# First layer of a two-layer transformer on 8 cores: scale rows interleaved, picks built by VectorE, two weight units ahead of the heads, packs one step ahead

## Chip, cores and metric

The kernel runs on the 8 cores of one Trainium2 chip. The time is the device time of the slowest core, in microseconds (us). Engines are named as in the profile: PE is TensorE's matmul, DVE is VectorE, ACT is ScalarE, POOL is GpSimd, SP is SyncE, which issues the DMAs.

## What is computed

Two layers on x (4 sequences, 512 positions, 256 features). Each normalises x, computes attention s and a feed-forward g from it, and adds s * silu(g). The change is in the first layer alone:

```python
def _L0_attn_ref(x, Wq, Wk, Wv, Wo, bo):        # 16 heads of 16
    q = (x @ Wq.T).reshape(b, t, H, HD).transpose(0, 2, 1, 3)
    ...
    scores = jnp.einsum('bhid,bhjd->bhij', q, k) / np.sqrt(HD)
    scores = jnp.where(causal[None, None], scores, -jnp.inf)
    attn = jax.nn.softmax(scores, axis=-1)
    out = jnp.einsum('bhij,bhjd->bhid', attn, v)
    return out.transpose(0, 2, 1, 3).reshape(b, t, d) @ Wo.T + bo

def _L0_ffn_ref(x, gate_W_packed, gate_scales, up_W_packed, ...):
    Wg = dequant_nvfp4(gate_W_packed, gate_scales)   # 2048 x 256, 4-bit codes, a scale per 32
    Wu = dequant_nvfp4(up_W_packed, up_scales)
    Wd = dequant_nvfp4(down_W_packed, down_scales)   # 256 x 2048
    gate, up = xt @ Wg.T, xt @ Wu.T
    gelu = jnp.tanh(0.7978845608028654 * (gate + 0.044715 * gate ** 3)) * gate * 0.5 + gate * 0.5
    return (gelu * up) @ Wd.T
```

The second layer has attention with 16 heads of 128 and a mixture of experts.

## The kernel before

Two cores share a sequence; in the first layer each does all of it. A float32 factor is carried as two 16-bit parts, high and low, and a product of two such factors is three matmuls (`split_product`, line 86), six for a 256-long sum.

**Start.** DVE, ACT and POOL normalise x and split it (`LayerNorm`, lines 93 to 193; the low part is L173), in two halves; PE turns them and runs filling matmuls (L577) before and behind. Then come the projections of q and k (four "chunks") and of the values. PE spreads a chunk's rows over heads with "picks", 0/1 matrices made from the identity (`stack_tile`, L717); ACT and DVE bring the eight tiles to SBUF.

**Heads.** For a head PE makes the scores (`maxima_scores`, L598) in three banks, DVE takes the negated row maxima (L961), and after every fourth head DVE splits these (L970, L972), PE turns them, ACT copies them out and SP writes them into rows of q. PE then makes the scores again, keys first, with the maxima taken off (`key_scores`, L624, L630); ACT takes the exponentials (L889) and the high part of the probabilities (L407), POOL the low part (L566), and PE multiplies by the values (`weighted`, L650). Heads 0 to 3 have their maxima taken ahead of the loop, with three of the projections between them.

**Weights.** The feed-forward's weights come in six units (`UNITS`): unit u is half the columns of gate, up or down (u = 0, 1, 2 the first halves, 3, 4, 5 the second). For a unit SP loads the codes, ACT packs their bytes (`unit_pack`, L819), DVE makes the f16 bits of both nibbles (`unit_bits`, L949 to L952), and four products of 128x1024 (`unit_weights`, L378) multiply each nibble by the high and the low scale. POOL does unit 0's products, DVE all others. The scales are loaded once (`each`), scaled and split by ACT and POOL, written to HBM as two tensors of rows, and read back for each unit by two spread DMAs that repeat each row over 16 partitions.

**Steps.** A loop over s = 0 to 18, unrolled and written for each engine by hand, sets the order. Step s has head h = s - 1 and feed-forward chunk f = s - 2: PE runs the key scores of h, the gate product of f (`hidden(0, f)`), the maxima's scores of head s + 4, the up product, `weighted(h - 1)` and the down product of f - 1, one behind the other. Where h is a multiple of 4 the key scores come behind the gate product (`late`). ACT squares the gate (L900), DVE goes on (L1057, "gate instruction"; L1071, L1079), with a tanh on ACT (L920) between, and POOL takes the low part of the hidden values (L395). `late_units` puts unit 2 into step 1 and units 3, 4, 5 into steps 4, 6, 8: bits and the first nibble's products at the step's end, the second nibble's at the end of the next. ACT packs unit 3 in step 2, unit 4 in step 5, unit 5 in step 7.

An instruction waits on semaphores that count the results of other engines; each engine takes its instructions in the order written.

## Time and profile before

| what | value |
|---|---|
| runs | 356.57, 357.72, 358.05 us; median 357.72 |
| profiled execution | 356.25 us, span of its slowest core (core 2) 354.5 us |
| spans of the eight cores | 349.6 to 354.5 us |
| busy in the span | PE 300.2 us (85%), DVE 277.6 (78%), ACT 199.2 (56%), POOL 179.7 (51%) |
| first layer | until about 170 us; the edited stretch is 0 to about 110 us |

Times in the trace are us from the start of core 2's span. In a timeline row the first number is the start and the second the time until the last of the row's instructions ended; what stands in brackets is how long the engine had been idle and what released it. PEclk is the clock that the chip granted to TensorE, as a share of 2.4 GHz.

### The profile page before, as it was taken

How to read it: one execution, taken by the hardware profiler on the slowest of the kernel's cores; microseconds unless marked ns; L12 is line 12 of the kernel's file. 1: busy time of each engine (PE TensorE's matmuls, PEld its weight loads, DVE VectorE, ACT ScalarE, POOL GpSimd, SP SyncE). 2: the span in 40 equal slices, each digit the busy share in tenths (PEclk: the TensorE clock that was granted, in tenths of full speed). 3: DMA queues.
4: the chain of work that ended last, by engine and by line, in shares of the span. 5: the costliest groups of instructions: out<-in, count | busy, mean ns of one | idle time of the engine just before them, and what ended most of it. 6: DMA issues, size and time to landing. Idle time of an engine off the chain costs nothing. (4 is left out here: it accounts for less than half of the span.)

```text
span 354.5 us, 6911 instructions; the slowest of 8 cores (349.6 to 354.5 us)
## 1 busy us (share of the span) xinstructions
PE 300.2 (85%) x2565; PEld 201.6 (57%) x2565; DVE 277.6 (78%) x632; ACT 199.2 (56%) x354; POOL 179.7 (51%) x119
## 2 busy tenths in 40 slices
PE   6697729899879879999887998787999769888994
PEld 2244205445445446565555776565868667777883
DVE  5859896999999756889677778899787825879764
ACT  4446834577546666755675676454787715454431
POOL 8564205546546546641456547354568653657100
PEclk9698968999999999999998999899899998999999
DMA  6482396000003012210278765457498990550000
GB/s 180 132 186 82 111 225 186 15 4 2 1 0 119 2 63 61 78 45 2 66 165 193 121 185 118 99 121 176 129 183 198 176 220 0 187 177 18 2 0 30
DMA packets 41157, 35.95 MB, mean 101 GB/s; under 512 B 27938, under 2 KB 35620, under 8 KB 41124
## 3 DMA queue, kind: packets, MB, share of 16 engines
q1 hardware_dynamic: 41124, 35.51, 40.8%
q8 instruction: 20, 0.33, 0.4%
q14 instruction: 13, 0.11, 0.1%
HBM read 27.94 MB, written 1.25 MB: 82 GB/s over the span
## 5 line engine op out<-in xcount | busy, mean ns | idle before, releaser
L566 POOL TENSOR_TENSOR b_pT<-b_ex,b_pT 128x1280 f16<-128x1280 f32 x16 | 42.1, 2632 | 26.8 <-ACT b_pT L407 26.8
L86 PE MATMUL bank<-s_xT,b_wffn 128*128 128x512 f16 x192 | 47.6, 388 | 5.0 <-DVE b_g L1071 5.0
L1224 POOL TENSOR_TENSOR s_w<-s_stage_pieces,s_w 128x1600 f16<-128x1600 f32 (+2 forms) x13 | 39.6, 3049 | 17.7 <-ACT s_w L1215 17.0
L1340 POOL TENSOR_TENSOR a_pn<-a_ex,a_pn 128x768 f16<-128x768 f32 x16 | 26.4, 1649 | 39.9 <-DVE a_pn L1602 30.5
L889 ACT ACTIVATE b_ex<-bank 128x512 f32<-128x512 f32 (+1 forms) x48 | 21.8, 526 | 32.5 <-PE bank L630 32.5
L395 POOL TENSOR_TENSOR b_hT<-b_gp,b_hT 128x512 f16<-128x512 f32 x15 | 20.4, 1362 | 35.4 <-ACT b_hT L895 35.4
L86 PE MATMUL bank<-s_xo,s_w 128*128 128x256 f16 x300 | 36.4, 278 | 0.0
L86 PE MATMUL bank<-a_pt,a_vv 128*128 128x256 f16 (+1 forms) x192 | 19.9, 258 | 14.7 <-DVE a_at L1608 6.8
L86 PEld LDWEIGHTS bank<-s_xo,s_w 128*128 128x128 f16 x300 | 30.0, 100 | 4.0
L86 PEld LDWEIGHTS bank<-s_xT,b_wffn 128*128 128x128 f16 x192 | 17.0, 99 | 24.6 <-DVE b_g L1071 6.3
L961 DVE CUSTOM_DVE_ANT_0 b_masked<-bank,b_causal 128x512 bf16<-128x512 f32 (+1 forms) x64 | 27.4, 484 | 3.2 <-PE bank L598 3.2
L1513 ACT ACTIVATE a_ex<-a_ex,a_nbias 128x512 f32<-128x512 f32 (+1 forms) x32 | 19.6, 614 | 16.5 <-DVE a_nbias L1588 16.2
L86 PE MATMUL bank<-s_wv,s_xT 128*128 128x128 f16 x384 | 27.2, 234 | 0.0
L86 PEld LDWEIGHTS bank<-a_pt,a_vv 128*128 128x128 f16 x192 | 16.4, 102 | 18.3 <-DVE a_at L1608 11.0
L86 PE MATMUL bank<-b_wdown,b_hT 128*128 128x256 f16 x192 | 23.6, 273 | 2.6 <-POOL b_hT L395 2.3
L86 PEld LDWEIGHTS bank<-s_wv,s_xT 128*128 128x128 f16 x384 | 25.3, 106 | 0.2
L86 PE MATMUL bank<-s_xT,s_wqk 128*128 128x512 f16 x96 | 23.5, 381 | 0.8 <-PEq L427 0.8
L1215 ACT ACTIVATE s_w<-s_stage_pieces 128x1600 f16<-128x1600 f32 (+2 forms) x13 | 18.6, 1427 | 6.4 <-DMA s_stage_pieces<-in_w 6.4
L86 PE MATMUL bank<-s_w,m_hT 128*128 128x256 f16 x150 | 18.4, 273 | 3.8 <-DVE m_hT L1808 3.7
L598 PE MATMUL bank<-b_ks,b_qs 48*128 48x512 f16 (+1 forms) x64 | 12.6, 307 | 10.1 <-DVE b_nm L961 7.8
L86 PEld LDWEIGHTS bank<-b_wdown,b_hT 128*128 128x128 f16 x192 | 17.5, 98 | 5.7 <-POOL b_hT L395 3.5
L577 PE MATMUL bank<-s_zeros 128*128 128x512 f16 x55 | 16.7, 469 | 3.3 <-POOL b_causal_t L531 3.3
(228 smaller groups left out, 691.1 us busy)
## 6 DMA issues: line engine op xcount, KB each, us to landing
s_stage_pieces<-in_w SPq DMA_DIRECT2D x8, 800.0 KB, 4.6
fp_codes<-in_codes SPq DMA_DIRECT2D x6, 512.0 KB, 9.8
s_stage_pieces<-in_w SPq DMA_DIRECT2D x4, 768.0 KB, 5.3
b_stage<-in_wqk SPq DMA_DIRECT2D x4, 512.0 KB, 3.6
s_stage_pieces<-in_wo SPq DMA_DIRECT2D x4, 512.0 KB, 4.6
s_stage_pieces<-in_wqk SPq DMA_DIRECT2D x4, 512.0 KB, 5.0
fp_scale_hi<-scale_rows_hi SPq DMA_DIRECT2D x6, 256.0 KB
fp_scale_lo<-scale_rows_lo SPq DMA_DIRECT2D x6, 256.0 KB
```

Source lines behind the costliest of these rows:

```text
L86: mm = pe.matmul(out, lhs[c][a], rhs[c][b], start=start and c == 0 and i == 0, stop=stop and c == n - 1 and i == 2, skip_group_check=True)
L395: eng.tensor_tensor(hT[:, s % 2, 1, :], gp[:, :], hT[:, s % 2, 0, :], ALU.subtract).then_inc(h_lo, 1)
L566: pool.tensor_tensor(pT[:, h % 2, 1, :], ex[:, h % 2, :], pT[:, h % 2, 0, :], ALU.subtract).then_inc(p_lo, 1)
L577: pe.matmul(bank[:, :].rearrange("p (a q) -> p a q", a=NT), zeros[:, :], zeros4, start=True, stop=True, skip_group_check=True)
L598: mm = pe.matmul(X[b][:, col:col + w], q[:, i * P:(i + 1) * P], k[:, 0:w], start=True, stop=True, skip_group_check=True)
L889: act.activation(ex[:, h % 2, c0:c1], X[b][:, 0:c1 - c0], ACT.Exp).then_inc(exp_done, 1)
L961: ins = dve.tensor_tensor_reduce(out=masked[:, b * T + col:b * T + col + w], in0=X[b][:, col:col + w], in1=causal[:, T - w:T], scale=-1.0, ...
L1215: act.activation(hi, full, ACT.Copy).then_inc(self.hi_done, 1)
L1224: eng.tensor_tensor(lo, full, hi, ALU.subtract).then_inc(self.lo_done, 1)
L1340: pool.tensor_tensor(pn[:, n % 2, 1, :], ex[:, n % 2, :], pn[:, n % 2, 0, :], ALU.subtract).then_inc(pn_lo, 1)
L1513: act.activation(s, s, ACT.Exp, bias=nbias[:, n % 2, i:i + 1], scale=-1.0, accum_out=rsum[:, n % 2, i:i + 1]).then_inc(exp_done, 1)
```

## The change

Scales: high and low rows of 128 alternate in one HBM tensor and one SBUF tile, one DMA writes them and one DMA per unit spreads them. Products: one instruction takes both nibbles (128x2048), reading the scale's rows twice; unit 0 on POOL keeps four of 128x1024. Picks: DVE builds them at its start, POOL no longer. POOL's low parts of the projection weights wait for the norm's second half. Order: the scales are loaded between x's halves and converted ahead of ACT's half of the norm; value tiles stand singly between the first heads and chunk 3's projection behind them; unit 1's products stand ahead of the loop; the gate product of chunk 0 moves to step 1; unit 2's bits stand in step 1, its products in step 2; units 3, 4, 5 have bits in steps 4, 6, 8 and all products at the end of steps 5, 7, 9, and ACT packs them in steps 3, 5, 7. The copies of wo and bo and `own` come later on ACT.

```diff
-        self.scales = [[sb(f"scale_{n}{m}", [P, MLP], dt) for m in range(3)] for n, dt in (("hi", BF16), ("lo", F16))]
+        self.scales = [sb(f"scale{m}", [P, 2, HALF0 // P, 2, P], U16) for m in range(3)]
...
-        QKV = [("chunk", 0, O_), ("chunk", 2, FB1_), ("chunk", 1, GB_), ("chunk", 3, UB_),
-               ("values", 0, FB0_), ("values", 1, O_)]
+        QKV = [("chunk", 0, O_), ("chunk", 2, FB1_), ("chunk", 1, GB_), ("values", 0, FB0_), ("values", 1, O_),
+               ("chunk", 3, UB_)]
...
+        def unit_weights(eng, u, nibbles):
...
+            n = nibbles.stop - nibbles.start
+            for a, dt in enumerate((BF16, F16)):
+                code = fp4.code[:, nibbles, :].bitcast(F16)
+                scale = fp4.scales[m][:, half:half + 1, :, a, :].bitcast(dt)
+                if m < 2:
+                    eng.tensor_tensor(wffn[m][:, a, nibbles, cols].rearrange("p b (s n) -> p b s n", n=P),
+                                      code.rearrange("p b (s n) -> p b s n", n=P),
+                                      scale.broadcast_to([P, n, HALF0 // P, P]), ALU.mult).then_inc(w_done, 1)
...
-            return {1: [2], 4: [3], 6: [4], 8: [5]}.get(s, [])
+            return {4: [3], 6: [4], 8: [5]}.get(s, [])
...
+                    if j:
+                        sp.dma_start(fp4.each[:, :, :], A["scales"].rearrange("p (m n) -> p m n", m=3)).then_inc(each_loaded, 16)
...
-                    for a in range(2):
-                        src = rows[a][m][:, cols].rearrange("g (r n) -> g r n", r=1).broadcast_to([GROUPS, SPREAD, HALF0])
-                        sp.dma_start(fp4.scales[a][m][:, cols], src).then_inc(scales_loaded[u % LOADS], 16)
+                    w = 2 * HALF0
+                    src = rows[m, :, half].rearrange("g s a n -> g (s a n)").rearrange("g (r n) -> g r n", r=1)
+                    sp.dma_start(fp4.scales[m][:, half].rearrange("p s a n -> p (s a n)"),
+                                 src.broadcast_to([GROUPS, SPREAD, w])).then_inc(scales_loaded[u % LOADS], 16)
...
-                pool.memset(pick[:, :, :, :, :, :], 0.0).then_inc(picks_made, 1)
-                pool.wait_ge(picks_made, 1)
-                by_head = ident[:, :].rearrange("p (h d) -> p h d", d=HD0)
-                for qk, a, slot in ((0, 0, 0), (0, 1, 1), (0, 0, 2), (1, 0, 0), (1, 0, 1), (1, 1, 2)):
-                    pool.tensor_copy(pick[:, qk, a, :, slot, :], by_head).then_inc(picks_made, 1)
...
+                    pool.wait_ge(ln.lo_ready[1], 1)
...
                 for h in range(LEAD):
                     maxima_scores(h)
-                    if h == 1:
-                        pe.wait_ge(qkvo_lo, 2)
-                    if h < 3:
-                        projection(3 + h)
+                    value_tile(h)
                 maxima_rows(0)
-                for i in range(4, 8):
+                projection(5)
+                for i in range(4, 7):
                     stack_tile(i)
...
-                    if 0 <= f < NCH0:
+                    if 0 < f < NCH0:
                         hidden(0, f)
...
                     if s == 1:
-                        pe.wait_ge(tile_on_act, 6)
+                        hidden(0, 0)
+                        stack_tile(7)
+                        pe.wait_ge(tile_on_act, 5)
...
                     if j == 0:
+                        act.wait_ge(each_loaded, 16)
+                        act.activation(fp4.each[:, :, :], fp4.each[:, :, :], ACT.Copy, scale=CODE_SCALE).then_inc(each_split[0], 1)
+                        act.wait_ge(each_split[0], 1)
+                        act.activation(fp4.each_hi, fp4.each[:, :, :], ACT.Copy).then_inc(each_split[0], 1)
                         ln.scalar_parts(act, 0)
...
-                    for u in late_units(s - 1):
-                        if u + 1 < len(UNITS):
-                            unit_pack(u + 1)
+                    for u in late_units(s + 1):
+                        unit_pack(u)
...
+                dve.memset(pick[:, :, :, :, :, :], 0.0).then_inc(picks_made, 1)
+                dve.wait_ge(picks_made, 1)
...
                 unit_bits(1)
+                projected_lo(5)
+                unit_weights(dve, 1, slice(0, 2))
...
                     if s == 1:
-                        for nib in range(2):
-                            unit_weights(dve, 1, nib)
...
+                        unit_bits(2)
...
+                    if s == 2:
+                        unit_weights(dve, 2, slice(0, 2))
                     for u in late_units(s - 1):
-                        unit_weights(dve, u, 1)
+                        unit_weights(dve, u, slice(0, 2))
                     for u in late_units(s):
                         unit_bits(u)
-                        unit_weights(dve, u, 0)
```

Two places show what moves. The first is DVE between the maxima of head 4 and those of head 5 (`L961` before and `L974` after are maxima). Before, from the last of head 4's on:

```order
L961 ISA b_nm 128x1
L378 TENSOR_TENSOR b_wffn<-fp_code,fp_scale_hi 128x1024
L378 TENSOR_TENSOR b_wffn<-fp_code,fp_scale_lo 128x1024
L378 TENSOR_TENSOR b_wffn<-fp_code,fp_scale_hi 128x1024
L378 TENSOR_TENSOR b_wffn<-fp_code,fp_scale_lo 128x1024
L949 TENSOR_SCALAR fp_code<-fp_packed 128x1024
L950 TENSOR_SCALAR fp_sign<-fp_packed 128x1024
L949 TENSOR_SCALAR fp_code<-fp_packed 128x1024
L950 TENSOR_SCALAR fp_sign<-fp_packed 128x1024
L952 TENSOR_TENSOR fp_code<-fp_code,fp_sign 128x2048
L378 TENSOR_TENSOR b_wdown<-fp_code,fp_scale_hi 128x4x256
L378 TENSOR_TENSOR b_wdown<-fp_code,fp_scale_lo 128x4x256
```

And in the changed kernel, at the same place:

```order
L974 ISA b_nm 128x1
L1085 SCALAR_TENSOR_TENSOR b_g<-b_g,bank 128x512
L962 TENSOR_SCALAR fp_code<-fp_packed 128x1024
L963 TENSOR_SCALAR fp_sign<-fp_packed 128x1024
L962 TENSOR_SCALAR fp_code<-fp_packed 128x1024
L963 TENSOR_SCALAR fp_sign<-fp_packed 128x1024
L965 TENSOR_TENSOR fp_code<-fp_code,fp_sign 128x2048
L974 ISA b_masked,b_nm<-bank,b_causal 128x512
```

Six products have left this place: unit 1's stand ahead of head 4's maxima, unit 2's behind those of head 6. The gate instruction of chunk 0 stands in front of the bits.

The second is DVE at the end of step 4 and of step 5, unit 3. Before, from chunk 2's last gate instruction to chunk 3's first:

```order
L1079 SCALAR_TENSOR_TENSOR b_gp<-b_g,bank 128x512
L949 TENSOR_SCALAR fp_code<-fp_packed 128x1024
L950 TENSOR_SCALAR fp_sign<-fp_packed 128x1024
L949 TENSOR_SCALAR fp_code<-fp_packed 128x1024
L950 TENSOR_SCALAR fp_sign<-fp_packed 128x1024
L952 TENSOR_TENSOR fp_code<-fp_code,fp_sign 128x2048
L378 TENSOR_TENSOR b_wffn<-fp_code,fp_scale_hi 128x1024
L378 TENSOR_TENSOR b_wffn<-fp_code,fp_scale_lo 128x1024
L1057 SCALAR_TENSOR_TENSOR b_g<-b_g,bank 128x512
```

In the changed kernel the bits end step 4, and both products end step 5:

```order
L1100 SCALAR_TENSOR_TENSOR b_gp<-b_g,bank 128x512
L962 TENSOR_SCALAR fp_code<-fp_packed 128x1024
L963 TENSOR_SCALAR fp_sign<-fp_packed 128x1024
L962 TENSOR_SCALAR fp_code<-fp_packed 128x1024
L963 TENSOR_SCALAR fp_sign<-fp_packed 128x1024
L965 TENSOR_TENSOR fp_code<-fp_code,fp_sign 128x2048
L1076 SCALAR_TENSOR_TENSOR b_g<-b_g,bank 128x512
```

and, behind the output of heads 2 and 3 in step 5:

```order
L998 RECIPROCAL b_orec<-bank 128x8
L999 COPY b_osum<-bank 128x128
L1003 TENSOR_TENSOR b_osum<-b_osum,bank 128x128
L1006 TENSOR_TENSOR b_o<-b_osum,b_orec 128x4x32
L377 TENSOR_TENSOR b_wffn<-fp_code,fp_scale 128x2x1024 x2
L1076 SCALAR_TENSOR_TENSOR b_g<-b_g,bank 128x512
```

Two products of 128x1024 are gone from the end of step 4, and the end of step 5 has two of 128x2x1024 where it had two of 128x1024. Units 4 and 5 repeat this in steps 6 to 9.

## Rows read from the trace of the kernel before

**Rows 1.** Cores: us from the first to the last instruction, mean granted TensorE clock.

```profile
core 2: 354.5 us, clock 0.950
```

**Rows 2.** Timeline, PE: start us, us, what, xcount [idle before <-what ended it].

```profile
13.61 1.04 PE L192 MATMUL bank<-s_ident,b_xn_parts 128*128 128x128 f16 x8 [2.71 <-DVE b_xn_parts L173]
...
17.43 4.76 PE L86 MATMUL bank<-s_xT,b_wqkv 128*128 128x512 f16 x18
```

**Rows 3.** Timeline, DVE, layer norm at the start.

```profile
6.14 1.87 DVE L162 TENSOR_SCALAR b_hT<-s_x,mv_ln,rstd_ln 128x256 f32<-128x256 f32 x2
...
9.02 0.77 DVE L173 TENSOR_TENSOR b_xn_parts<-b_hT,b_xn_parts 128x512 f16<-128x512 f32 x1
...
10.96 2.60 DVE L173 TENSOR_TENSOR b_xn_parts<-b_hT,b_xn_parts 128x512 f16<-128x512 f32 x1
```

**Rows 4.** Timeline, POOL, the same stretch.

```profile
5.72 1.79 POOL L541 MEMSET b_pick<- 128x2048 f16 x1
...
10.88 2.13 POOL L552 TENSOR_TENSOR b_wqkv<-b_ex,b_wqkv 128x1024 f16<-128x1024 f32 x1 [0.31 <-ACT b_wqkv L835]
```

**Rows 5.** Timeline, DVE, first maxima of head 0 and of head 1.

```profile
24.39 0.69 DVE L961 CUSTOM_DVE_ANT_0 b_masked<-bank,b_causal 128x512 bf16<-128x512 f32 x1 [1.05 <-PE bank L598]
...
26.44 0.69 DVE L961 CUSTOM_DVE_ANT_0 b_masked<-bank,b_causal 128x512 bf16<-128x512 f32 x1 [0.32 <-PE bank L598]
```

**Rows 6.** Timeline, PE, between the scores of heads 0 and 1.

```profile
24.61 1.47 PE L86 MATMUL bank<-s_xT,b_wqkv 128*128 128x512 f16 x6
```

**Rows 7.** Timeline, DVE, from head 4's maxima to head 5's.

```profile
38.91 0.69 DVE L961 CUSTOM_DVE_ANT_0 b_masked<-bank,b_causal 128x512 bf16<-128x512 f32 x1 [1.20 <-PE bank L598]
...
40.56 3.10 DVE L378 TENSOR_TENSOR b_wffn<-fp_code,fp_scale_hi 128x1024 f16<-128x1024 f16 x1
...
45.58 0.43 DVE L949 TENSOR_SCALAR fp_code<-fp_packed 128x1024 uint16<-128x1024 uint16 x1
...
47.05 1.22 DVE L952 TENSOR_TENSOR fp_code<-fp_code,fp_sign 128x2048 uint16<-128x2048 uint16 x1
...
50.11 0.68 DVE L961 CUSTOM_DVE_ANT_0 b_masked<-bank,b_causal 128x512 bf16<-128x512 f32 x1
```

**Rows 8.** Timeline, POOL, low part of head 0's probabilities.

```profile
40.50 2.62 POOL L566 TENSOR_TENSOR b_pT<-b_ex,b_pT 128x1280 f16<-128x1280 f32 x1 [9.81 <-ACT b_pT L407]
```

**Rows 9.** Timeline, PE, steps 1 to 3.

```profile
51.06 1.31 PE L598 MATMUL bank<-b_ks,b_qs 48*128 48x512 f16 x4 [7.80 <-DVE b_nm L961]
52.30 2.74 PE L86 MATMUL bank<-s_xT,b_wffn 128*128 128x512 f16 x6
```

**Rows 10.** Windows: busy us (instructions) of each engine, PEclk, DMA share, GB/s.

```profile
52.00:54.00 2.00, 2.00 (x8) 0.61 (x6) 2.00 (x9) 1.11 (x2) 1.33 (x1) 0.50 0.84 195
59.30:116.00 56.70, 50.97 (x451) 28.35 (x450) 53.57 (x138) 35.21 (x61) 31.87 (x17) 1.00 0.10 32
```

**Rows 11.** Timeline, ACT, step 5.

```profile
73.99 0.61 ACT L900 ACTIVATE b_g<-bank 128x512 f32<-128x512 f32 x1
```

**Rows 12.** Timeline, DVE, steps 3 to 6.

```profile
59.29 0.69 DVE L1057 SCALAR_TENSOR_TENSOR b_g<-b_g,bank 128x512 f32<-128x512 f32 x1 [2.32 <-ACT b_g L900]
...
61.66 1.49 DVE L970 TENSOR_SCALAR b_nmp<-b_nm 128x16 f16<-128x16 f32 x1
...
74.63 0.69 DVE L1057 SCALAR_TENSOR_TENSOR b_g<-b_g,bank 128x512 f32<-128x512 f32 x1
...
79.56 0.68 DVE L378 TENSOR_TENSOR b_wffn<-fp_code,fp_scale_hi 128x1024 f16<-128x1024 f16 x1
...
80.76 0.68 DVE L1057 SCALAR_TENSOR_TENSOR b_g<-b_g,bank 128x512 f32<-128x512 f32 x1
```

**Rows 13.** Timeline, POOL, step 6.

```profile
80.14 1.73 POOL L395 TENSOR_TENSOR b_hT<-b_gp,b_hT 128x512 f16<-128x512 f32 x1 [0.74 <-ACT b_hT L895]
```

**Rows 14.** Timeline, PE, steps 6 and 7.

```profile
81.93 1.49 PE L86 MATMUL bank<-b_wdown,b_hT 128*128 128x256 f16 x12
...
84.22 1.46 PE L86 MATMUL bank<-s_xT,b_wffn 128*128 128x512 f16 x6
```

149 lines of the change are left out of this document (77 added, 72 removed).

## The prediction

> **What bounds the kernel now.** I read the cores first: core 2 is the slowest, with a span of 354.5 us in an execution of 356.25 us [rows 1]. The sum is made against this execution, 1.5 us under the median of the runs shown (357.72), and its difference is carried over to the median. About 0.5%, 1.8 us, is what a measurement of this kernel can tell from no change.
>
> The chain of waits that ended last covers only the last 5 us, in the second layer, and says nothing on the edited stretch. So I followed the first layer's timeline engine by engine. Three things are to be seen.
>
> First, the layer norm's second half. VectorE's last subtraction takes 2.60 us and ends at 13.56, though its sister on the same shape took 0.77 [rows 3]: POOL's subtraction runs from 10.88 to 13.01 at the same time [rows 4]. VectorE's first normalising pair took 1.87 us beside POOL's memset of the picks (5.72 to 7.51). Where both engines work on SBUF alone, one waits for the other. PE turns the result at 13.61, fills, and starts projecting at 17.43 [rows 2].
>
> Second, heads 0 to 3. VectorE starts a head's maxima every 2.05 us (24.39 to 26.44), and 0.32 of it is a wait for PE [rows 5]; PE has a projection of 1.47 us between two heads [rows 6].
>
> Third, the hole. From head 4 to head 5 VectorE takes 11.2 us (38.91 to 50.11): unit 1's first product takes 3.10 us because POOL is at head 0's low part (40.50 to 43.12) [rows 7, 8]; then come three more products, unit 2's bits (45.58 to 48.27) and two of its products. PE waits 7.80 us of that and then has six matmuls in 2.74 us [rows 9], at a granted clock of 0.50, the lower level of 1.2 GHz [rows 10]; at the upper level such six take 1.47 [rows 6].
>
> After that VectorE sets the pace: it is busy for 53.6 of the 56.7 us from 59.3 on [rows 10]. Steps 5 and 9 are special, since their key scores come behind the gate product. VectorE can't start step 5 before ScalarE's square ends at 74.60 [rows 11], and it starts at 74.63 without having been idle [rows 12]: unit 3's bits and two products fill that wait exactly.
>
> **The change, part by part.**
> *Start.* The picks leave POOL (the memset alone is 1.79 us), so that its low part of the scales can start when ScalarE is done. VectorE's normalising loses a stall of 1.1 us, and POOL's weight subtraction now waits for the norm, which removes a stall of 1.8 us at 10.96. Against this, ScalarE converts the scales (about 1 us) ahead of its half of the norm, and VectorE, which waits for ScalarE, starts the norm's second half near 8.2. The low part ends near 11.3 instead of 13.56: **-2.2**. Bounds: -0.5 if POOL's memsets hold VectorE's six copies of the picks, since a memset did hold VectorE at 6.14 [rows 3, 4]; -2.7 if nothing does. I take a value near the latter, as the copies are short. PE's filling behind the turn is a fixed number of matmuls, so projecting moves with it [rows 2].
>
> *Heads 0 to 3.* Between two heads PE now has one value tile, six matmuls of 256 columns, half of the 1.47 us [rows 6]. The wait of a third of a microsecond goes, three times: **-1.0**. The front leads by 3.2.
>
> *Before head 4.* This lead is partly spent. Chunk 3's projection (1.47) now stands behind the heads, so does ScalarE's table load, and VectorE has unit 1's two products to do as well. One over both nibbles is costed by the nearest row, the same engine's 128x2048 instruction of 1.22 us [rows 7]: 2.4 for two. Head 4's maxima start near 37.7 instead of 38.9; 1.2 of the 3.2 are left.
>
> *The hole.* From head 4 to head 5 VectorE then has the maxima (1.65), the step's first gate instruction (0.6), a wait of 0.8 until POOL's low part of head 0 ends near 40.8, and unit 2's bits (2.7): head 5 at 43.4, **-6.7**. But the last of the bits waits for the four before it, at 42.3, and POOL's low part of head 1 arrives at 42.3 to 42.4. If it gets in, VectorE waits its 2.6 us [rows 8]: head 5 at 45.9, **-4.2**. That is a race within 0.1 us, and the slowest of eight cores counts.
>
> *Step 3.* Unit 2's products (2.4) lie in VectorE's wait of 2.32 us before 59.29 [rows 12] and cost next to nothing; without that wait, 2.4. ScalarE packs unit 3 in step 3, ahead of head 2's probabilities, which brings POOL's low part 0.9 later against VectorE. VectorE's cast of the maxima, held 1.3 us today (61.66 took 1.49), is then held some 2.3. The lead at the end of step 3 is 3.4 with the slip in the hole; without it 7.6, as PE would be spared the lower clock too. I take the middle, **-5.5**, the front's gain included.
>
> *Steps 4 to 10.* A unit's four products, split over two steps, become two longer ones in the later step. In step 4 this frees 1.2 us that only filled the wait for the square; in step 5 it adds 1.2 where VectorE sets the pace: 79.56 to 80.76 [rows 12] becomes 79.56 to 82.0. Steps 8 and 9 are the same. POOL's low part of the hidden layer comes at 80.14 [rows 13], within the first product. Either it waits for both, and PE's down product, now at 81.93 [rows 14], waits 1.2; or it gets between them, and VectorE waits 1.15. Followed through: step 6 starts 1.2 later, step 6's own product moved out gives 0.75 back, in step 7 the cast of the maxima meets POOL's low part (+1.8), step 9 brings 1.2, less what PE's slack takes (0.9 from the down product's end to the next gate product at 84.22, of it 0.6 free). In all **+3.1**. Bounds: +0.5 (slack takes most, no meeting) and +4.7 (POOL between the products each time). I take a value nearer the upper end, since today's rows fit without a gap.
>
> *Without cost.* One spread DMA per unit in place of two: the queue's issues are off the path, and unit 1's scales are wanted only near 35. The scales' DMA ahead of x's second half: VectorE's wait for ScalarE covers it. The copies of wo and own: in ScalarE's idle time. If the spreads came late, VectorE would wait ahead of head 4, a microsecond for each late one.
>
> The sum is -5.5 + 3.1 = **-2.4 us**: 356.25 becomes 353.85, and the median 357.7 becomes **355.3 us**.
>
> **A rule weighed.** A product of 128x2048 on plain rows takes 1.22 us [rows 7]; the changed ones read the scale's rows twice and in pieces of 128, for which there is no row. The Trainium skill (Vector Engine (DVE) Microarchitecture Reference, 5.1 Performance modes) says that two 16-bit sources keep two elements per cycle when a row is read again, while one element read again and again falls to one. By the first half of that rule the sum stands; by the second the products would go as in rival 3.
>
> **Rivals.**
> 1. *The lead is given back whole.* POOL slips into the hole (lead 3.4) and steps 4 to 10 cost 3.1: 357.4. For it: VectorE's 53.6 of 56.7 busy us [rows 10], where moved work can't vanish. Against it: the slip must hit the slow core. Chance 0.24, no change.
> 2. *Slower.* The regrouped products cost their upper bound: POOL gets between the two in steps 5, 7 and 9 and delays each following gate (+4.7), and the picks on VectorE hold the start, so that 2.1 of lead reach step 3. That is +2.6: 360.3. It decides as soon as the give-back exceeds the lead by 1.8. For it: 80.14 falls within the first product. Against it: the rows show no POOL instruction that got between two VectorE instructions without a semaphore between them. Chance 0.14.
> 3. *Half rate.* If the scale operand costs the rate, a product goes as the 512-column f32 instruction does (0.69, some 0.6 apart [rows 12]), thus 2.4 instead of 1.2 us. Six of them are on the path in steps 5, 7 and 9: +7, in sum +4.6, 362.3. Chance 0.06.
> 4. *More.* No slip and little give-back (0.5 to 2.5): -5 to -7, so about 351.5. For it: the slip is a race. Chance 0.16.
>
> **How the numbers follow.** The forecast, 353.5 to 357, has 0.40; four fifths of it are faster by over 1.8. With rival 4 that makes faster 0.48. The rest of it and rival 1 make no change 0.32, rivals 2 and 3 slower 0.20. The range is 350.5 to 360.3: it leaves out rival 3 and the ends of rivals 2 and 4, together under 0.2.
>
> **What would show it.** Right: VectorE's last norm subtraction at 0.8 us and ending near 11.3; heads 1.7 us apart; head 5's maxima 4 to 7 us before 50.11, and PE's 7.80 under 6; VectorE idle over 1 us ahead of the gate instruction in steps 5 and 9; a larger lead at step 3 than at step 11. Wrong: products of 2.4 us; a norm that ends after 13; a compute engine that waits for scales or codes; a lead that stays the same from step 3 on.

## The result: slower by 1.1%

| | before | after |
|---|---|---|
| median of 7 runs | 357.02 us | 360.96 us |
| lowest and highest | 355.99 and 358.22 | 359.06 and 362.45 |
| profiled execution, span of its slowest core | 356.25, 354.5 (core 2) | 360.89, 359.2 (core 4) |

The ratio is 1.0109, 95% interval 1.0067 to 1.015: some 3.9 us slower, where 2.4 us faster was forecast. Ratios here and below compare only runs in which both halves of the chip ran alike.

First the cores of the profiled execution after.

```profile
core: us from the first to the last instruction, mean granted TensorE clock
core 0: 351.6 us, clock 0.959
...
core 4: 359.2 us, clock 0.939
...
core 7: 352.1 us, clock 0.949
```

The eight lie 7.6 us apart; before it was 4.9 (349.6 to 354.5). So from here on each stage is read on all eight cores of each profiled execution, and a number without a core is the median of the eight. The second layer takes 177 to 182 us in both kernels, differing from core to core; the median core's loss is made ahead of it. "Lead" is by how much the changed kernel is earlier.

| stage (us from the start) | before | after | lead |
|---|---|---|---|
| VectorE's last low part of the norm ends | 13.4 | 13.0 | 0.4 |
| maxima of head 0 begin | 24.3 | 23.0 | 1.3 |
| maxima of head 4 | 38.8 | 38.5 | 0.3 |
| maxima of head 5 | 50.0 | 46.9 | 3.1 |
| gated product of chunk 0 (L1079, after: L1100) | 55.0 | 51.9 | 3.1 |
| gated product of chunk 3 | 78.0 | 77.0 | 1.0 |
| gated product of chunk 9 | 121.2 | 123.4 | -2.2 |
| second layer's first projection | 172.4 | 174.6 | -2.2 |
| the same, slowest core | 173.0 | 179.0 | -6.0 |
| half-clock time between 28 and 126 us | 13.7 | 25.6 | |

The last row adds up the windows of 2 us in which the granted clock was below 1.00, each with its share at the lower level (1.2 GHz).

A VectorE instruction is called held where it takes longer than the same one takes with GpSimd at rest, and GpSimd is at work beside it. Its row then starts when it could have begun and contains the wait. "Cast" is each of the two instructions of 128x16 that split the maxima, "pair" the two products of 128x2048 of a unit, "OR" the last of the bits instructions (128x2048).

These are the rows of the timeline of core 4 after that answer to [rows 3, 4, 7, 8, 9, 12, 13]:

```profile
7.57 0.75 DVE L140 BATCH_NORM_STATS2 stats_ln<-s_x 128x6 f32<-128x256 f32 x2 [1.81 <-DMA s_x<-in_x]
...
12.27 0.69 DVE L173 TENSOR_TENSOR b_xn_parts<-b_hT,b_xn_parts 128x512 f16<-128x512 f32 x1
...
23.31 8.36 POOL L377 TENSOR_TENSOR b_wffn<-fp_code,fp_scale 128x1024 f16<-128x1024 f16 x4 [6.32 <-DMA fp_scale<-scale_rows]
...
29.45 0.18 DVE L983 TENSOR_SCALAR b_nmp<-b_nm 128x16 f16<-128x16 f32 x1
29.66 2.04 DVE L985 SCALAR_TENSOR_TENSOR b_nmp<-b_nm,b_nmp 128x16 f16<-128x16 f32 x1
...
31.92 2.59 PE L86 MATMUL bank<-s_xT,b_wqkv 128*128 128x512 f16 x6
...
41.52 2.62 POOL L573 TENSOR_TENSOR b_pT<-b_ex,b_pT 128x1280 f16<-128x1280 f32 x1 [1.54 <-ACT b_pT L414]
...
42.42 2.00 DVE L962 TENSOR_SCALAR fp_code<-fp_packed 128x1024 uint16<-128x1024 uint16 x1 [0.23 <-ACT fp_packed L830]
...
45.01 2.87 POOL L573 TENSOR_TENSOR b_pT<-b_ex,b_pT 128x1280 f16<-128x1280 f32 x1 [0.88 <-ACT b_pT L414]
...
45.46 3.51 DVE L965 TENSOR_TENSOR fp_code<-fp_code,fp_sign 128x2048 uint16<-128x2048 uint16 x1
48.89 0.68 DVE L974 CUSTOM_DVE_ANT_0 b_masked<-bank,b_causal 128x512 bf16<-128x512 f32 x1
...
51.07 2.74 PE L86 MATMUL bank<-s_xT,b_wffn 128*128 128x512 f16 x6
...
80.50 3.32 DVE L377 TENSOR_TENSOR b_wffn<-fp_code,fp_scale 128x2048 f16<-128x2048 f16 x2
...
81.08 1.65 POOL L402 TENSOR_TENSOR b_hT<-b_gp,b_hT 128x512 f16<-128x512 f32 x1 [0.75 <-ACT b_hT L907]
...
103.57 2.56 PE L86 MATMUL bank<-s_xT,b_wffn 128*128 128x512 f16 x6 [2.30 <-DVE b_g L1092]
...
109.96 0.69 DVE L1076 SCALAR_TENSOR_TENSOR b_g<-b_g,bank 128x512 f32<-128x512 f32 x1 [3.07 <-ACT b_g L911]
```

What is to be seen: VectorE waits 1.81 us for x's second half. POOL's products of unit 0 run from 23.31 to 31.67; of VectorE's two casts of the first maxima, 0.17 us each before, one takes 0.18 and the other 2.04, and it ends as the last of those products does. The first bits instruction of unit 2 takes 2.00 instead of 0.42 and ends after POOL's low part of head 0; the OR takes 3.51 instead of 1.22, since POOL's low part of head 1 got in 0.45 us before it. At 80.50 the pair of products takes 3.32: POOL's low part is ready at 81.08, within the first of them, and takes 1.65 instead of 1.16, so it waits for the first, and the second product waits for it; the pairs of steps 7 and 9 take 3.33 and 3.32. The maxima, which read a PSUM bank, keep their length beside POOL.

Core 4 is the slowest, and not typical ahead of head 4. On six of the eight cores both first casts took 0.17 us; only core 0 (0.81) and core 4 (2.04) had one held. Core 7:

```profile
29.74 0.17 DVE L985 SCALAR_TENSOR_TENSOR b_nmp<-b_nm,b_nmp 128x16 f16<-128x16 f32 x1
...
34.38 1.16 POOL L564 TENSOR_TENSOR b_wo<-b_gp,b_wo 128x512 f16<-128x512 f32 x1 [5.04 <-ACT b_wo L887]
...
34.83 2.93 DVE L377 TENSOR_TENSOR b_wffn<-fp_code,fp_scale 128x2048 f16<-128x2048 f16 x2
```

There the pair of unit 1 is held instead, by the low part of wo (2.93 for 2.35), as on every core but core 4.

The windows of 2 us around step 7, core 4 after; the granted clock is the column before the last two:

```profile
core 4: us, PE busy (x) PEld busy (x) DVE busy (x) ACT busy (x) POOL busy (x), PEclk, DMA share, GB/s
102.00:104.00 2.00, 0.43 (x2) 0.26 (x3) 1.91 (x8) 0.00 (x0) 1.15 (x1) 0.95 0.00 0
104.00:106.00 2.00, 2.00 (x6) 0.45 (x3) 1.97 (x6) 0.00 (x0) 0.00 (x0) 0.50 0.00 0
106.00:108.00 2.00, 1.64 (x9) 0.65 (x8) 0.90 (x1) 0.43 (x1) 0.00 (x0) 0.70 0.00 0
```

PE idles 2.30 us behind the long pair, its granted clock falls to 1.2 GHz, and it needs 2.56 us for a product that takes 1.47 at the upper level; VectorE then waits 3.07 us for its gate. Before, six cores, core 2 among them, had no such stretch behind 60 us, and cores 3 and 4 had one each (88 to 98 and 92 to 100 us); after, all eight have.

### The profile page after: what moved, and what is told of

Read it like the earlier page. It is cut to its first block and busy times, and to the rows that moved or that the text cites. A ratio compares the mean times of both kernels' runs of the same rounds, so it can differ in the third digit from the quotient of the medians.

```text
span 359.2 us, 6891 instructions; the slowest of 8 cores (351.6 to 359.2 us)
## 1 busy us (share of the span) xinstructions
PE 304.7 (85%) x2565; PEld 201.7 (56%) x2565; DVE 283.1 (79%) x629; ACT 199.3 (55%) x354; POOL 178.6 (50%) x112
## 5 line engine op out<-in xcount | busy, mean ns | idle before, releaser
L86 PE MATMUL bank<-s_xT,b_wffn 128*128 128x512 f16 x192 | 51.3, 411 | 6.4 <-DVE b_g L1092 6.4
L573 POOL TENSOR_TENSOR b_pT<-b_ex,b_pT 128x1280 f16<-128x1280 f32 x16 | 44.7, 2793 | 13.8 <-ACT b_pT L414 13.8
L402 POOL TENSOR_TENSOR b_hT<-b_gp,b_hT 128x512 f16<-128x512 f32 x15 | 19.5, 1298 | 44.1 <-ACT b_hT L907 44.1
L86 PE MATMUL bank<-s_xo,s_w 128*128 128x256 f16 x300 | 35.2, 273 | 0.0
L86 PE MATMUL bank<-a_pt,a_vv 128*128 128x256 f16 (+1 forms) x192 | 19.9, 258 | 14.1 <-DVE a_at L1630 6.8
L974 DVE CUSTOM_DVE_ANT_0 b_masked<-bank,b_causal 128x512 bf16<-128x512 f32 (+1 forms) x64 | 27.2, 483 | 2.0 <-PE bank L605 2.0
L605 PE MATMUL bank<-b_ks,b_qs 48*128 48x512 f16 (+1 forms) x64 | 14.5, 332 | 8.0 <-DVE b_nm L974 5.5
L86 PE MATMUL bank<-a_kk,a_qq 128*128 128x512 f16 (+1 forms) x96 | 18.2, 326 | 0.6 <-DVE a_nbias L1610 0.6
## 6 DMA issues: line engine op xcount, KB each, us to landing
fp_codes<-in_codes SPq DMA_DIRECT2D x6, 512.0 KB, 10.3
```

The source lines that it names most:

```text
L86: mm = pe.matmul(out, lhs[c][a], rhs[c][b], start=start and c == 0 and i == 0, stop=stop and c == n - 1 and i == 2, skip_group_check=True)
L402: eng.tensor_tensor(hT[:, s % 2, 1, :], gp[:, :], hT[:, s % 2, 0, :], ALU.subtract).then_inc(h_lo, 1)
L573: pool.tensor_tensor(pT[:, h % 2, 1, :], ex[:, h % 2, :], pT[:, h % 2, 0, :], ALU.subtract).then_inc(p_lo, 1)
L605: mm = pe.matmul(X[b][:, col:col + w], q[:, i * P:(i + 1) * P], k[:, 0:w], start=True, stop=True, skip_group_check=True)
L974: ins = dve.tensor_tensor_reduce(out=masked[:, b * T + col:b * T + col + w], in0=X[b][:, col:col + w], in1=causal[:, T - w:T], scale=-1.0, ...
```

## Experiments

**The theory** after these rows: two losses that I had not priced. (1) x's second half is late; (2) VectorE is held wherever one of its SBUF-to-SBUF instructions meets one of POOL's, at the casts, the bits and the pairs. Rivals: the grouping of the late units costs it by itself; the new form of the products; the picks. Every experiment changes the kernel after, but for number 8. Ratios are to the kernel before, measured beside it, with their 95% interval; kernels whose intervals overlap by much aren't told apart. In each block A, B and C are the theories put down before the run.

| | ratio | head 4 | head 5 | chunk 0 | chunk 3 | 3 to 9 | second layer | half clock |
|---|---|---|---|---|---|---|---|---|
| before | | 38.8 | 50.0 | 55.0 | 78.0 | 43.2 | 172.4 | 13.7 |
| after | 1.0109 (1.0067 to 1.0150) | 38.5 | 46.9 | 51.9 | 77.0 | 46.6 | 174.6 | 25.6 |
| 1 nibbles | 1.0088 (1.0052 to 1.0124) | 37.4 | 45.8 | 50.7 | 75.5 | 46.5 | 173.3 | 17.1 |
| 2 start | 1.0179 (1.0132 to 1.0226) | 39.2 | 48.2 | 53.2 | 78.6 | 47.4 | 178.3 | 34.1 |
| 3 bits 2 | 0.9978 (0.9943 to 1.0013) | 37.7 | 41.3 | 46.1 | 72.8 | 46.4 | 171.0 | 18.8 |
| 4 picks | 1.0109 (1.0040 to 1.0179) | 38.2 | 46.7 | 51.7 | 76.8 | 47.5 | 175.2 | 27.3 |
| 5 start, cast | 1.0037 (0.9998 to 1.0076) | 38.8 | 44.7 | 49.7 | 75.0 | 47.2 | 173.2 | 29.0 |
| 6 bits 2, cast | 1.0036 (0.9997 to 1.0075) | 40.9 | 44.8 | 49.8 | 74.1 | 47.6 | 173.1 | 20.5 |
| 7 all, cast | 0.9964 (0.9932 to 0.9996) | 38.8 | 42.7 | 47.6 | 72.6 | 47.6 | 171.4 | 23.8 |
| 8 before, grouped | 1.0240 (1.0199 to 1.0281) | 38.1 | 48.8 | 54.4 | 76.4 | 53.4 | 182.4 | 30.7 |
| 9 unit 0 on VectorE | 1.0031 (0.9996 to 1.0066) | 37.6 | 45.4 | 50.4 | 75.1 | 48.8 | 175.6 | 23.9 |
| 10 products first | 1.0068 (1.0015 to 1.0121) | 37.6 | 41.3 | 46.3 | 71.6 | 49.3 | 172.7 | 20.4 |
| 11 both | 1.0034 (0.9996 to 1.0072) | 37.6 | 44.0 | 49.0 | 74.0 | 47.3 | 172.4 | 20.5 |
| 12 low part first | 1.0023 (0.9987 to 1.0059) | 40.6 | 44.4 | 49.4 | 74.3 | 47.5 | 173.5 | 22.2 |
| 13 wait for pair | 0.9987 (0.9956 to 1.0018) | 38.2 | 42.0 | 46.9 | 71.4 | 48.9 | 171.4 | 20.5 |
| 14 wait in steps | 0.9922 (0.9889 to 0.9955) | 38.2 | 42.0 | 47.0 | 71.5 | 44.9 | 168.7 | 15.4 |

"3 to 9" is the time from chunk 3's gated product to chunk 9's. Each column is a median of its own over the cores of one profiled execution.

**1. Nibbles apart again.**
```diff
                     for u in late_units(s - 1):
-                        unit_weights(dve, u, slice(0, 2))
+                        unit_weights(dve, u, slice(1, 2))
                     for u in late_units(s):
                         unit_bits(u)
+                        unit_weights(dve, u, slice(0, 1))
```
`unit_done` counts the added products.


> The changed kernel with the products of units 3, 4 and 5 cut again by nibble half: the low half's two behind the unit's bits in steps 4, 6 and 8, the high half's two in steps 5, 7 and 9. Everything else stays, the interleaved rows too.
> Theory A (the time is lost in steps 4 to 10, because VectorE's work lies bunched): in the changed kernel the nine steps from the first gate to the tenth gate's place took 60.8 to 63.8 us against 56.8 to 57.0 before, TensorE sat idle 2.3 us behind the 3.3 us pair of products of step 7 and its granted clock fell to half at 86 and at 104 us. With the halves back the eight steps behind the gate at 59 us take 57 to 58 us, no stretch behind 62 us is at half clock, the second layer begins 2.5 to 5 us earlier (171 to 172.5 on the median core), and the time is 356.5 to 358, ratio 0.998 to 1.003.
> Theory B (the loss is made ahead of 59 us: the late half of x, and the held casts and bits): the steps change by under 1 us, time 360 to 361, ratio 1.008 to 1.011.
> Theory C (the products in the interleaved form are themselves dearer): the 128x1024 products take over 0.8 us where nothing else runs, against 0.68 before, the unit's slot is as long as in the changed kernel, time 360 to 361.


A missed: the stretch 3 to 9 did not shrink (46.5), and the ratio, 1.0088, is B's. Against C: two 128x1024 products take 1.29 us where nothing meets them (core 1, 104.40), the length of two before. Step 5 on core 3:

```profile
83.75 1.16 POOL L402 TENSOR_TENSOR b_hT<-b_gp,b_hT 128x512 f16<-128x512 f32 x1 [2.38 <-ACT b_hT L907]
...
83.89 2.10 DVE L965 TENSOR_TENSOR fp_code<-fp_code,fp_sign 128x2048 uint16<-128x2048 uint16 x1
...
86.03 3.70 DVE L377 TENSOR_TENSOR b_wffn<-fp_code,fp_scale 128x1024 f16<-128x1024 f16 x2
...
86.28 2.90 POOL L573 TENSOR_TENSOR b_pT<-b_ex,b_pT 128x1280 f16<-128x1280 f32 x1 [1.37 <-ACT b_pT L414]
```

POOL was 0.14 us ahead of the OR; what came behind shifted by a fraction, and POOL's next low part got between the two products. From chunk 4 to chunk 5 it is 11.2 us on the median core, where the kernel before has 8.9. Cutting the products back is not enough.

**2. Start as before.**
```diff
                 for j in range(2):
-                    if j:
-                        sp.dma_start(fp4.each[:, :, :], A["scales"].rearrange("p (m n) -> p m n", m=3)).then_inc(each_loaded, 16)
...
+                sp.dma_start(fp4.each[:, :, :], A["scales"].rearrange("p (m n) -> p m n", m=3)).then_inc(each_loaded, 16)
                 w0 = A["wqkv0"].rearrange("(c p) n -> p c n", p=P)
```
and ScalarE's two conversions go behind `ln.scalar_parts(act, 0)`.


> The changed kernel with the start's order as before: the load of the scales behind both halves of x, and ScalarE's two conversions of them behind the normalised parts of half 0. Picks stay with VectorE, the rows interleaved.
> Theory A (at the start the early load of the scales pushed x's second half from 4.97 to 7.57 us): the statistics of half 1 begin at 5.5 to 5.7 us without a wait on a transfer, VectorE's last low part ends at 10.6 to 11.3 us (12.96 in the changed kernel, 13.56 before), the first projection begins at 13.9 to 14.6 us (16.24). Behind it heads 0 to 3 stand at least 1.5 us earlier. How much reaches the end depends on the stalls of the hole: 0.5 to 2.3 us, time 358.7 to 360.4, ratio 1.004 to 1.010; unit 0's first product on GpSimd starts at 22 to 23.5, since the one write of the rows takes 5.5 us wherever it stands.
> Theory B (the start's lead is given back whole in the steps, since they are bound by VectorE's bunched work): the same start, but the gate at 59 us moves by under 0.5 us and the time stays at 360.5 to 361.5.


The start came nearly as A says: the norm's last low part ends at 11.57 (A had 10.6 to 11.3), and head 0 begins at 20.6 on all eight cores. But the kernel was the slowest of those with this start, beyond the times of both theories. Core 5:

```profile
25.19 6.27 POOL L377 TENSOR_TENSOR b_wffn<-fp_code,fp_scale 128x1024 f16<-128x1024 f16 x3
...
27.30 2.12 DVE L982 TENSOR_SCALAR b_nmp<-b_nm 128x16 f16<-128x16 f32 x1
...
29.45 2.04 DVE L984 SCALAR_TENSOR_TENSOR b_nmp<-b_nm,b_nmp 128x16 f16<-128x16 f32 x1
...
31.54 0.29 PE L615 MATMUL bank<-s_ident,b_nmp 128*32 128x128 f16 x1 [4.82 <-DVE b_nmp L984]
31.76 2.74 PE L86 MATMUL bank<-s_xT,b_wqkv 128*128 128x512 f16 x6
```

Two casts of 128x16 take 4.2 us together, each as long as what is left of a product of unit 0; PE idles 4.82 us and comes back at the lower clock. Unit 0's products are tied to a transfer (they begin at 21.6 to 23.1 us), so earlier heads move the casts into them.

**3. Bits of unit 2 later.**
```diff
                     if s == 1:
...
-                        unit_bits(2)
...
                     if s == 2:
+                        unit_bits(2)
                         unit_weights(dve, 2, slice(0, 2))
```


> The changed kernel with the bits of unit 2 taken from step 1 (ahead of heads 5 and 6) to the end of step 2, ahead of unit 2's products.
> Theory A (VectorE's bits of unit 2, held 1.6 us and 2.3 us by GpSimd's low parts of the exponentials, take the lead of the hole): in the changed kernel they fill 42.42 to 48.89 us, head 5's maxima begin at 48.89. With them gone head 5 begins at 43.0 to 44.5 us, TensorE's idle stretch of 5.53 us ahead of hidden(1,0) falls below 2 us, its clock is at half for under 6 us in 42 to 60 us instead of 16, and the second gate at 67.8 us comes no later (the bits and products then stand ahead of it, 5 us). Time 358 to 360.5, ratio 1.003 to 1.009: the steps' loss of 4 us stays.
> Theory B (the bits cost the same wherever they stand, since VectorE is the bound in steps 2 and 3): head 5 begins earlier, the gate at 67.8 us moves by under 0.5 us, time 360.5 to 361.5.


A, and more than it asked for (0.9978, and head 5 at 41.3 on the median core instead of 46.9): the first gated product comes 5.8 us earlier. Of that 3.6 us reach the second layer. The ratio differs from after's by 1.3%; it isn't told apart from the kernel before. The bits' place in the hole was the largest loss of the front that a run here has undone.

**4. Picks on GpSimd.**
```diff
 # gpsimd, ahead of the low part of the scales
+                pool.memset(pick[:, :, :, :, :, :], 0.0).then_inc(picks_made, 1)
...
+                    pool.tensor_copy(pick[:, qk, a, :, slot, :], by_head).then_inc(picks_made, 1)
 # vector
-                dve.memset(pick[:, :, :, :, :, :], 0.0).then_inc(picks_made, 1)
...
-                    dve.tensor_copy(pick[:, qk, a, :, slot, :], by_head).then_inc(picks_made, 1)
```


> The changed kernel with the picks filled by GpSimd again (memset and six copies).
> Theory A (the picks cost VectorE nothing while x's second half is what it waits for, and cost GpSimd what it had idle): VectorE waits for x's first half, the statistics of half 1 still begin at 7.5 us with a wait on the transfer, GpSimd's low part of the scales starts at 9.2 to 9.6 us instead of 7.14, so unit 0's first product starts 1.5 to 2.5 us later than 23.31; the normalisation meets GpSimd's copies (one of its instructions takes over 1.5 us), low part ends 12.9 to 14. Time 360.5 to 362.5, ratio 1.010 to 1.015.
> Theory B (the picks on VectorE are what made the start late): the low part ends before 12 us, time 358.5 to 360, ratio 1.004 to 1.008.


The time is A's, 1.0109, the same as with the picks on VectorE: within 0.7%, the reach of its interval, they are worth nothing either way. A's detail was wrong: unit 0 begins at 19.9 to 23.7 us, no later, since it waits for the spread DMA.

**5, 6, 7. A wait for the casts.**
```diff
                 for nib in range(2):
+                    if nib:
+                        pool.wait_ge(nmp_done, 1)
                     unit_weights(pool, 0, slice(nib, nib + 1))
```
added to number 2, to number 3, and to both edits together.


> The second experiment's kernel (start's order as before) with one wait more: GpSimd begins the high half's products of unit 0 only when VectorE has cast the first maxima (nmp).
> Theory A (the start's lead was eaten where GpSimd's 2.1 us products of unit 0 hold VectorE's two casts): without the wait heads 0 to 3 began at 20.6 us on every core (24.3 before), the casts at 27.3 were held 0.6 to 2.1 and 2.0 us, TensorE sat idle up to 4.82 us, and head 4 began at 38.1 to 40.7, no earlier than before (38.9). With it both casts take 0.2 us each, TensorE's chunk 3 runs at 1.5 us instead of 2.7, head 4 begins at 35.5 to 37.5 us, 2.5 us earlier on the median, and the first layer ends 2 to 3 us earlier than in the second experiment: second layer from 175.3 to 176.5 on the median core (178.3), time 359.5 to 361, ratio 1.009 to 1.013.
> Theory B (head 4 waits for VectorE's own work, bits and products of unit 1, wherever the casts stand): head 4 moves by under 1 us, time 361.5 to 363.

> The third experiment's kernel (bits of unit 2 at the end of step 2) with the same wait of GpSimd for the casts of the first maxima.
> Theory A (holds of VectorE by GpSimd carry the loss): on cores where unit 0's products reach into the casts (3 to 5 of 8) head 4 begins 0.8 to 2 us earlier, the slowest cores gain most; the second layer begins at 170 to 171 us on the median core (171.0) and at most at 172 on the slowest (173.0); time 353.5 to 355.5, ratio 0.992 to 0.998.
> Theory B (what is gained there is lost in steps 3 to 9, whose lengths come in fixed values of 5.9, 6.8, 7.8 and 8.6 us by the phase of the two engines): time 355 to 356.5, ratio 0.996 to 1.000.

> All three edits on the changed kernel: start's order as before, bits of unit 2 at the end of step 2, GpSimd's wait for the casts.
> Theory A (late x, held casts and held bits are what kept the changed kernel's lead from arising): heads 0 to 3 from 20.6 us on all cores, head 4 at 34.5 to 36.5, the first gated chunk at 42.5 to 45 us (46.1 in the third experiment, 51.9 in the changed kernel, 55.0 before); the steps still cost 3.5 us more than before; second layer from 167.5 to 170 us on the median core, time 350.5 to 354, ratio 0.983 to 0.993.
> Theory B (the steps are paced by something else, a transfer or ScalarE, and take back what is gained): the second layer begins at 171 us or later, time 355 to 357.


In 5 the second layer came 5.1 us earlier than in 2, more than A said, but not by A's way: head 4 hardly moved. Unit 0's products now end at 32.0, and unit 1's bits, which wait for them, begin only then (core 1 has VectorE idle for 2.58 us there). The gain lies in the hole: the OR at 43.80 takes 1.23 us on core 1, because POOL's low part of head 1 comes 0.31 us behind it. In 6 the same delay costs 3.2 us at head 4, and more than the casts had cost: A and B both missed that, and 6 seems slower than 3 (1.0036 against 0.9978). In 7 heads 0 to 3 come 3.7 us earlier than before and head 4 doesn't: A missed, and the second layer at 171.4 is B's. Its ratio is below 1, by 0.4%.

**8. The kernel before, grouped.**
```diff
                     for u in late_units(s - 1):
+                        if s > 2:
+                            unit_weights(dve, u, 0)
                         unit_weights(dve, u, 1)
                     for u in late_units(s):
                         unit_bits(u)
-                        unit_weights(dve, u, 0)
+                        if s == 1:
+                            unit_weights(dve, u, 0)
```


> The kernel before with one thing changed: the low half's products of units 3, 4 and 5 stand beside the high half's, in steps 5, 7 and 9 (four products in a row), not behind the unit's bits in steps 4, 6 and 8.
> Theory A (the grouping of the late units costs the 3.2 to 3.7 us that the changed kernel's steps 4 to 9 are longer): before, the distances of the gated chunks 4 to 9 were 5.7, 8.9, 6.7, 7.8, 5.9 and 8.2 us, in the changed kernel 7.8, 8.6, 7.8, 7.8, 7.8 and 7.1; here they take the second pattern, sum 45.5 to 47 instead of 43.2, everything ahead of 78 us as before; time 359 to 360.5, ratio 1.007 to 1.011.
> Theory B (the cutting by nibble half gave no gain back in the first experiment, so it is the phase of the two engines and not the grouping): sum 43 to 44.5, time 356 to 357.5, ratio 0.999 to 1.003.


The sign is A's, the size is far above it: 10.2 us in the stretch 3 to 9 where A had 2.3 to 3.8. Core 1, step 5:

```profile
79.31 0.69 DVE L378 TENSOR_TENSOR b_wffn<-fp_code,fp_scale_hi 128x1024 f16<-128x1024 f16 x1
79.91 0.68 DVE L378 TENSOR_TENSOR b_wffn<-fp_code,fp_scale_lo 128x1024 f16<-128x1024 f16 x1
80.51 1.65 DVE L378 TENSOR_TENSOR b_wffn<-fp_code,fp_scale_hi 128x1024 f16<-128x1024 f16 x1
82.08 3.09 DVE L378 TENSOR_TENSOR b_wffn<-fp_code,fp_scale_lo 128x1024 f16<-128x1024 f16 x1
...
79.89 1.73 POOL L395 TENSOR_TENSOR b_hT<-b_gp,b_hT 128x512 f16<-128x512 f32 x1 [0.74 <-ACT b_hT L895]
81.57 3.05 POOL L566 TENSOR_TENSOR b_pT<-b_ex,b_pT 128x1280 f16<-128x1280 f32 x1
```

Four short products in a row give POOL's two low parts two gaps, and each gap costs VectorE the wait for an instruction of POOL's. From chunk 3 to chunk 4 it is 10.3 us where the kernel before has 5.7: 3.4 of the 4.6 are the two holds (1.65 and 3.09 instead of 0.68 each), 1.2 the two products that now stand here. So the grouping costs by itself, 1.2 us, and more through what it meets; the changed kernel's two longer products offer one gap only.

**9, 10, 11. Moving the work.** 9, on top of edits 2 and 3, with unit 1's pair behind the first gate:
```diff
-                for nib in range(2):
-                    unit_weights(pool, 0, slice(nib, nib + 1))
...
                     projected_lo(i)
+                unit_weights(dve, 0, slice(0, 2))
                 unit_bits(1)
                 projected_lo(5)
-                unit_weights(dve, 1, slice(0, 2))
...
-                        unit_bits(2)
+                        unit_weights(dve, 1, slice(0, 2))
```
10, on top of edit 3; 11 has both.
```diff
+                    for u in late_units(s - 1):
+                        unit_weights(dve, u, slice(0, 2))
                     if 0 <= h - 1 < H0 - 1 and (h - 1) % 2:
                         output_begin((h - 1) // 2)
...
-                    for u in late_units(s - 1):
-                        unit_weights(dve, u, slice(0, 2))
```


> The changed kernel with the start's order as before and the bits of unit 2 at the end of step 2, and the four products of unit 0 taken from GpSimd: VectorE does them as two 128x2048 products behind the value tiles' low parts; the products of unit 1 follow the first gate in step 1. GpSimd has no long instruction left between 16 and 34 us.
> Theory A (what kept head 4 at 38.5 us, though heads 0 to 3 came 3.7 us earlier, are holds by GpSimd's products of unit 0, first of the casts, then of bits and products of unit 1): both casts take 0.2 us, unit 0's pair 2.4, the bits 2.7, no instruction of VectorE between 27 and 36 us takes over 1.25 us; head 4 begins at 34 to 36 us, the first gated chunk at 43 to 45.5 (47.6 in the seventh experiment), and the second layer at 167.5 to 169.5 us on the median core (171.4). Time 351 to 353.5, ratio 0.985 to 0.992.
> Theory B (VectorE's added 2.4 us cost as much as the holds did): head 4 at 37 us or later, second layer at 170.5 or later, time 354 to 356.

> The third experiment's kernel with the pairs of products of units 3, 4 and 5 moved ahead of the four short output instructions in steps 5, 7 and 9, right behind the gated product.
> Theory A (a pair takes 3.3 us instead of 2.35 since GpSimd's low part of the hidden chunk gets in ahead of its second product): now both are begun before GpSimd's low part is ready, they take 2.35 us, GpSimd's instruction waits instead; of the distances of the gated chunks 4 to 9 (7.8, 8.6, 7.8, 8.0, 7.8, 7.1 in the third experiment) the 7.8 ones become 6.5 to 7.1, the sum falls by 1.5 to 3 us, the half-clock stretches behind 80 us become fewer; time 352.5 to 354.5, ratio 0.988 to 0.995.
> Theory B (the distance is set by TensorE and the low part that is now later): the sum changes by under 0.7 us either way, time 355 to 357.

> The ninth and the tenth experiment's edits together.
> Theory A (holds are local, so the gains add): first gated chunk as in the ninth, distances as in the tenth; second layer from 165.5 to 168 us on the median core; time 349.5 to 352.5, ratio 0.981 to 0.989.
> Theory B (an earlier start shifts the phase of the two engines and another pair of instructions meets): no better than the better one of the two by over 0.5 us.


All three missed A; 10 missed both theories, and in 11 the gains did not add, as its B says. In 9 the casts take 0.2 us and head 4 begins at 37.6, but the pair of unit 1, which I had put behind the gate, meets the low parts of heads 0 and 1 (core 1):

```profile
39.21 2.61 POOL L570 TENSOR_TENSOR b_pT<-b_ex,b_pT 128x1280 f16<-128x1280 f32 x1 [5.92 <-ACT b_pT L414]
...
39.80 6.65 DVE L377 TENSOR_TENSOR b_wffn<-fp_code,fp_scale 128x2048 f16<-128x2048 f16 x2
...
42.73 2.64 POOL L570 TENSOR_TENSOR b_pT<-b_ex,b_pT 128x1280 f16<-128x1280 f32 x1 [0.91 <-ACT b_pT L414]
```

The same pair that takes 2.35 us alone takes 6.65: one low part ahead of its first product, one ahead of its second. On core 0 it took 4.24, as POOL came 0.1 us later (42.83), behind the second product, and waited in its turn (3.69 instead of 2.61). In 10 the pair of step 5 took 3.94 and the last output instruction, 0.29 us long alone, 1.99; the stretch 3 to 9 grew to 49.3. So each move freed some instructions and had others held.

**12. Low part first**, on number 9; unit 1's pair leaves its place behind the first gate.
```diff
                 unit_weights(dve, 0, slice(0, 2))
-                unit_bits(1)
                 projected_lo(5)
+                unit_bits(1)
+                unit_weights(dve, 1, slice(0, 2))
```


> The ninth experiment's kernel (start's order, bits of unit 2 at the end of step 2, unit 0 on VectorE) with two things moved on VectorE: the low part of chunk 3 ahead of the bits of unit 1, and the products of unit 1 back behind those bits, ahead of head 4, as in the changed kernel.
> Theory A (in the ninth experiment the pair of unit 1, behind the first gate, took 4.2 to 6.65 us instead of 2.35 since it met GpSimd's low parts of the exponentials of heads 0 and 1, and stack tile 7 waited for the low part behind the bits): the pair ends before GpSimd's first low part and takes 2.35 to 2.5 us, head 4 begins at 37 to 39 us, head 5 at 40 to 42 (44.0 to 46.4), the first gated chunk at 44.5 to 47 (50.4), the second layer at 168.5 to 171 us on the median core (175.6), time 351.5 to 355, ratio 0.986 to 0.997.
> Theory B (the pair meets GpSimd here too, since tile 7 and with it the exponentials of head 0 are earlier): the pair takes over 3.3 us, head 5 at 43 or later, time 356 to 358.5.


B, on five of the eight cores: there head 4 begins at 40.6 us, on the other three at 38.2; on core 0, one of the five, the pair takes 4.77 us.

**13. Nothing moved, POOL waits.**
```diff
                     if 0 <= h < H0:
+                        if h == 0:
+                            pool.wait_ge(w_done, unit_done(1))
                         pool.wait_ge(p_hi, h + 1)
```
**14. The same in the steps**, on top of 13.
```diff
                     if 0 <= f - 1 < NCH0 - 1:
+                        for u in late_units(s - 2):
+                            pool.wait_ge(w_done, unit_done(u))
+                        for u in late_units(s - 1):
+                            pool.wait_ge(code_ready, u + 1)
                         hidden_lo(pool, f - 1)
```


> The twelfth experiment's kernel with one wait more and nothing moved: GpSimd begins the low part of head 0's exponentials only when VectorE has the products of unit 1.
> Theory A (the meeting itself costs the time): in the twelfth the pair of unit 1 took 4.77 us on 5 cores, where GpSimd's low part began at 36.85 us between its two instructions, and head 4 began at 40.6; on the other 3 cores head 4 began at 38.2. With the wait the pair takes 2.35 us and head 4 begins at 38.2 us on all 8 cores, head 5 at 41.5 to 42.2, the first gated chunk at 46.5 to 47.2 (49.4), the second layer 1.5 to 2.5 us earlier than in the twelfth: 171 to 172 us on the median core (173.5), time 354 to 356, ratio 0.992 to 0.999.
> Theory B (VectorE would be late there anyway, or GpSimd's later low part delays TensorE's weighted sums as much): head 5 at 44 or later on over half of the cores, time 356.5 to 358.

> The thirteenth experiment's kernel with the same kind of wait in the steps: GpSimd begins the hidden chunk's low part only behind VectorE's pair of products (after steps 5, 7, 9) or behind its OR (after steps 4, 6, 8).
> Theory A (the longer distances are the pair's 3.3 us instead of 2.35 and the OR's 2.1 instead of 1.23): the pair takes 2.35 us, the OR 1.23, the distances of gated chunks 4 to 9 sum to 43 to 45.5 us instead of 47 to 48, fewer half-clock stretches behind 80 us, second layer from 167.5 to 170 us on the median core, time 350.5 to 354, ratio 0.982 to 0.992.
> Theory B (TensorE waits for the low part, which now ends up to 1 us later, and the distance is set by it): the instructions shorten, the sum stays within 1 us of the thirteenth's, time within 1 us of it.


These decide. From number 12 (core 0):

```profile
35.88 4.77 DVE L377 TENSOR_TENSOR b_wffn<-fp_code,fp_scale 128x2048 f16<-128x2048 f16 x2
...
36.85 2.72 POOL L570 TENSOR_TENSOR b_pT<-b_ex,b_pT 128x1280 f16<-128x1280 f32 x1 [3.55 <-ACT b_pT L414]
```

and number 13 (core 3):

```profile
35.89 2.36 DVE L377 TENSOR_TENSOR b_wffn<-fp_code,fp_scale 128x2048 f16<-128x2048 f16 x2
38.17 0.68 DVE L973 CUSTOM_DVE_ANT_0 b_masked<-bank,b_causal 128x512 bf16<-128x512 f32 x1
...
38.35 2.61 POOL L572 TENSOR_TENSOR b_pT<-b_ex,b_pT 128x1280 f16<-128x1280 f32 x1 [5.04 <-DVE b_wffn L377]
```

With the same instructions in the same order, one wait brings head 4 to 38.1 or 38.2 us on all eight cores, from 38.2 to 40.6, and the second layer 2.1 us earlier, as A says. The measured times of 12 and 13 aren't told apart (1.0023 and 0.9987). Number 14, core 5:

```profile
75.85 2.35 DVE L377 TENSOR_TENSOR b_wffn<-fp_code,fp_scale 128x2048 f16<-128x2048 f16 x2
78.12 0.68 DVE L1080 SCALAR_TENSOR_TENSOR b_g<-b_g,bank 128x512 f32<-128x512 f32 x1
...
78.28 1.16 POOL L402 TENSOR_TENSOR b_hT<-b_gp,b_hT 128x512 f16<-128x512 f32 x1 [2.96 <-DVE b_wffn L377]
...
79.49 1.48 PE L86 MATMUL bank<-b_wdown,b_hT 128*128 128x256 f16 x12 [1.54 <-POOL b_hT L402]
```

The pair is back at 2.35 us: of the 24 pairs of steps 5, 7 and 9 on the eight cores 18 were held in the changed kernel, 16 in 13, none in 14. The stretch 3 to 9 is 4.0 us shorter than in 13, and on six cores no half-clock stretch is left behind 60 us. Theory B's wait is there too: the low part comes later, and TensorE waits for it (1.54 us here); the sum is a gain nonetheless. One core of eight began head 4 at 40.4. Number 14 is the fastest kernel of this study, 0.8% faster than the kernel before and about 1.9% faster than the changed one (0.9922 to 1.0109).

## Why the prediction was wrong

Two terms failed most: the scales' load, costed at nothing, and the lead at the end of step 3.

*Start, -2.2 us.* It was -0.4; by head 0 the lead was 1.3. The step that failed is one that I had costed at nothing: "The scales' DMA ahead of x's second half: VectorE's wait for ScalarE covers it." VectorE's statistics of the second half began at 7.57 instead of 4.97 us. Experiment 2 gives the price: 1.4 us at the norm's end (11.6 against 13.0). The stalls of 1.87 and 2.60 us that were to go [rows 3], went: none of VectorE's instructions there is over 0.75 us after.

*Heads 0 to 3, -1.0.* Right: a head every 1.65 us instead of 2.05, in sum 1.2.

*Before head 4, 1.2 of lead left.* 0.3 on the median core and -0.95 on core 4. The spending of 2.0 us was near what came: from the first cast to head 4 it is 8.15 us on the six cores with no cast held, where it was 6.6 on the median core before, 1.5 more. Of that 0.9 is the added work and 0.6 a hold, the pair of unit 1 beside wo's low part: the later copy of wo, too, had been costed at nothing. On core 4 it is 10.4 us: there the second cast was held 1.9. Unit 0's products on POOL were in the trace before, from 21.2 us on, and ended ahead of the casts, which took 0.2 us at 32.3; I never asked what they would meet once the heads came earlier. Experiments 2 and 5 show it.

*The hole, a lead of 6.7 or 4.2 at head 5.* The order of events was right, and the race that it named, POOL's low part of head 1 against the last of the bits, was lost on seven of eight cores (the eighth, core 0, began head 5 at 44.4). The lead on the median core was 3.1, and 1.2 on core 4.

*Step 3, a lead of 5.5 at its end.* This is the term that decides: 1.0 (chunk 1's gated product at 63.0 instead of 64.0), 4.5 short. Of these, 2.1 come from taking the middle of a race, 3.4 if it is lost and 7.6 if it is won, that nearly every core lost; 1.1 were missing at head 5 already (3.1 instead of 4.2); 1.3 step 3 lost beyond its forecast. The cast of the second maxima took 2.42 or 2.43 us on seven cores, as the prediction said. What it left out is how far the lower clock reaches. The first product behind the hole takes 2.74 us in both kernels [rows 9], and the next, chunk 1's gate, took 1.46 on seven cores before and 2.77 on six after. That is 1.3 us, the size of what is missing, though no run sets it apart. Core 2 before:

```profile
56.81 1.46 PE L86 MATMUL bank<-s_xT,b_wffn 128*128 128x512 f16 x6
```

Core 4 after:

```profile
55.85 2.77 PE L86 MATMUL bank<-s_xT,b_wffn 128*128 128x512 f16 x6
```

*Steps 4 to 10, +3.1.* Right in size: the stretch 3 to 9 is 3.4 us longer. (The terms that the prediction lists, 1.2 - 0.75 + 1.8 + 1.2 less 0.6, give 2.9.) From chunk 3 to chunk 4 on core 4 it is 7.8 us instead of 5.8 on core 2: about the 1.2 of the two moved products and a hold of 1.0 (3.32 instead of 2.35). VectorE's idle time ahead of the gates of steps 5 and 9 came (1.27 us or more), and in step 7 the cast took 1.3 on the median core instead of 0.23. That POOL gets between the products nearly each time is what the prediction gave to rival 2. I had counted against it that no row shows POOL between two VectorE instructions without a semaphore between them; that was absence of rows, not evidence. That half-clock stretches behind 80 us would come on every core, where two had them before, was not foreseen.

*Rivals.* Rival 2 came nearest (360.3): both of its parts, a late start and the gap between the products, took place, though the start for another reason (the late x and not the picks). That its time is so near is partly luck: it had 2.1 of lead and 4.7 of cost, where the median core had 1.0 and 3.2, and the rest of the 3.9 is spread between cores. Rival 3 is dead: two products of 128x2048 with the re-read scale rows take 2.35 us alone, 1.2 each. The trace so agrees with the Trainium skill (Vector Engine (DVE) Microarchitecture Reference, 5.1 Performance modes), by which a row read again and again keeps the rate of two elements per cycle.

*Median and slowest.* The median core lost 2.2 us, the measured time 3.9. The difference is spread: VectorE begins on x's second half at 6.0 to 7.9 us on the eight cores where it began at 4.5 to 5.7, and the second layer begins 6.7 us apart instead of 2.5. The slowest counts. That late x makes the spread is shown for the start (head 0 at one time on all cores in experiment 2); for the end it is not, as experiment 2 still had 4.5 us there.

What stays open: which part of the 3.4 us in the steps beyond chunk 4 is moved work, which the hold itself and which the lower clock behind it; 14 removed the last two together, and its stretch is still 1.7 us longer than before. No run takes back the later packs, the later copies of wo, bo and `own`, or the new places of the value tiles, so their share isn't shown.

## What to carry over

When a lead is forecast, list for each SBUF-to-SBUF instruction of VectorE on the path which GpSimd instruction will be running at its new time, tiny casts first; a hold costs what is left of GpSimd's instruction, whatever VectorE's own length is. Where two such streams can't be kept apart by placing, let the engine with more slack wait on the other's counter; here such waits made the kernel 1.0% faster (1.0023 in experiment 12 to 0.9922 in 14), where only one move did more, that of the bits of unit 2 out of the hole (1.3%), and the moves of experiments 9 to 12 gained nothing on it. And don't put a load that nobody hurries for ahead of one that starts the chain.

## What the runs showed of the hardware

- A hold is independent of VectorE's own length: a 128x16 cast took 2.12 us against 0.17 alone, a 128x2048 pair 6.65 against 2.35. The maxima, which read PSUM, were never held: the 128x512 ones took 0.67 to 0.69 us on all eight cores of all sixteen profiled executions up to 130 us, beside POOL's products too. The Trainium skill (SBUF — State Buffer, Who interferes with whom) says that, for the kinds of instruction it names, VectorE and GpSimd take a shared pair of ports for a whole instruction, and that the order of issue decides who blocks; the trace agrees, down to 0.1 us (42.73 against 42.83 in experiment 9).
- The engine that waits gets in at the boundary between two instructions that VectorE issues back to back: between two products of 128x2048 (3.32 us for the pair behind a low part of 1.16) and between two of 128x1024 (experiment 8).
- TensorE's granted clock fell after idle stretches of 2.3 us (core 4, 103 us) and 2.9 us (31 us), and the next six matmuls took 2.56 and 2.59 us instead of 1.47: there an idle wait of VectorE's making was paid a second time. Not every such stretch does it: on core 3 of experiment 13 TensorE idled 2.41 us up to 33.07, and the next six took 1.46.
- One write of the interleaved rows (192 KB) landed 5.5 us after its issue at 8.15 us, but 2.2 us after its issue at 11.12 (experiment 2, core 5): issued three microseconds later, it arrived at the same time, about 13.5.
